# A graph layer on one core: ScalarE builds the last selection matrices, window columns are loaded by fours, bulk places move, one bias product per bank

**Trace summary.** How to read it: one execution, slowest core, us unless ns; L and a number is a source line. 1 busy time by engine, 2 the same in 40 slices (tenths; PEclk the granted TensorE clock), 3 DMA queues, 4 the chain that set the end, 5 groups by cost and what they waited for, 6 DMA issues and landing times. The chain is left out here.

```text
span 2704.1 us, 54160 instructions
## 1 busy us (share of the span) xinstructions
PE 2226.7 (82%) x12062; PEld 1745.0 (65%) x12062; DVE 1899.5 (70%) x4557; ACT 1406.1 (52%) x2232; POOL 1676.1 (62%) x1608
## 2 busy tenths in 40 slices
PE   5587677777787888888888888889999999968766
PEld 4465555655565676667676666777777777746545
DVE  7275676877765777777777767777777777746588
ACT  5476455665666455655655555556666665510012
POOL 1447676777777776776766656667777777740000
PEclk9798888999988999999999999999999999989988
DMA  8837685434434666665555666666666666548734
GB/s 276 219 87 226 213 286 165 156 127 154 129 126 130 212 192 206 197 202 186 183 177 168 210 210 200 200 217 199 201 199 194 203 194 200 178 150 231 216 104 131
DMA packets 371577, 503.89 MB, mean 186 GB/s; under 512 B 69201, under 2 KB 295153, under 8 KB 371474
## 3 DMA queue, kind: packets, MB, share of 16 engines
q1 hardware_dynamic: 281474, 277.54, 35.3%
q0 software_dynamic: 76272, 211.67, 23.5%
q10 hardware_dynamic: 13728, 13.67, 1.6%
HBM read 313.34 MB, written 189.37 MB: 186 GB/s over the span
## 5 line engine op out<-in xcount | busy, mean ns | idle before, releaser
L662 POOL DMA_INDIRECT by_node<-work,target x784 | 834.5, 1064 | 376.8 <-issue 218.9
L648 POOL DMA_INDIRECT work<-hn_tab,dst_c x784 | 820.2, 1046 | 273.3 <-issue 227.5
L972 PE MATMUL z3a<-a_p,f_p 128*128 128x512 f32 x1176 | 403.2, 452 | 40.0 <-DVE a_p L1274 39.9
L1274 DVE TENSOR_TENSOR a_p<-stage,a_p 128x512 fp32r<-128x512 f32 x392 | 264.1, 690 | 201.5 <-ACT a_p L775 153.6
L953 PE MATMUL wa<-f_p,a_p 128*128 128x256 f32 x2352 | 388.7, 315 | 0.0
L792 ACT ACTIVATE stage<-z3a,fb_sb 128x512 f32<-128x512 f32 x196 | 134.8, 688 | 455.4 <-PE z3a L972 455.4
L953 PE MATMUL wb<-f_p,a_p 128*128 128x256 f32 x2352 | 354.3, 297 | 0.0
L953 PEld LDWEIGHTS wa<-f_p,a_p 128*128 128x128 f32 x2352 | 340.6, 210 | 11.9 <-issue 2.2
L972 PE MATMUL z3b<-a_p,f_p 128*128 128x512 f32 x1176 | 341.2, 399 | 0.0
L953 PEld LDWEIGHTS wb<-f_p,a_p 128*128 128x128 f32 x2352 | 310.6, 193 | 15.1
L972 PEld LDWEIGHTS z3a<-a_p,f_p 128*128 128x128 f32 x1176 | 225.3, 197 | 142.5 <-issue 65.8
(11 more groups left out here) (194 smaller groups left out, 3928.0 us busy)
## 6 DMA issues: line engine op xcount, KB each, us to landing
x_sb<-by_node SPq DMA_DIRECT2D x264, 528.0 KB
work<-dist SPq DMA_DIRECT2D x196, 128.0 KB
work<-env_d SPq DMA_DIRECT2D x196, 128.0 KB
by_node<-zeros SPq DMA_DIRECT2D x126, 132.0 KB, 3.0
by_node<-zeros SPq DMA_DIRECT2D x8, 1716.0 KB, 18.5
by_node<-zeros SPq DMA_DIRECT2D x4, 3300.0 KB, 28.2
by_node<-zeros SPq DMA_DIRECT2D x49, 264.0 KB
work<-hn_tab,dst_c POOLq DMA_INDIRECT x784
```

Source lines behind the costliest of these rows:

```text
L648: pool.indirect_dma_start(out=hn_g[q][j // 2][:, (j % 2) * HID:(j % 2 + 1) * HID], out_offset=None, in_=hn_tab, in_offset=bass.IndirectOff ...
L662: pool.indirect_dma_start(out=by_node, out_offset=bass.IndirectOffsetOnAxis(ap=target[q][:, j:j + 1], axis=0), in_=mrow[q][:, j, :], in_of ...
L972: i = nc.tensor.matmul(z3[m][:], f2_p[wi][:, kk, m * P:(m + 1) * P], a2_p[c1][ai][:, kk, :], start=kk + term == 0, stop=kk + term == 3)
L1274: V.tensor_tensor(a2_p[k % 2][1][:, m, :], a2[m], a2_p[k % 2][0][:, m, :].bitcast(F32), ALU.subtract).then_inc(done, 1)
```

**Timings so far.**

| what | value |
|---|---|
| time, median of 3 runs | 2694.7 us (2691.38 to 2702.92) |
| the profiled execution's own time, and its span | 2705.84 us, 2704.1 us |
| TensorE busy | 2226.7 us (82%) |
| VectorE busy | 1899.5 us (70%) |
| GpSimd busy | 1676.1 us (62%) |
| ScalarE busy | 1406.1 us (52%) |
| mean granted TensorE clock | 0.942 |

**Reference program.**

```python
h = relu(layernorm(x))                                  # 6250 x 256
env = 0.5 * (cos(d * pi / 10) + 1) * (d < 10)
rbf = exp(-0.5 * ((d[:, None] - centers) / (abs(widths) + 1e-5)) ** 2)   # 64 a edge
r = silu((rbf * env[:, None]) @ rbf_w1 + rbf_b1) @ rbf_w2 + rbf_b2
W = silu(r @ filt_w1 + filt_b1)
W = silu(W @ filt_w2 + filt_b2) @ filt_w3 + filt_b3     # 256 a edge
msg = (h[dst] @ node_w + node_b) * W
agg = segment_sum(msg, src, num_segments=6250)
h = h + agg
out = layernorm(h) * ln_g + ln_b
return x + out * sigmoid(out @ gate_w + gate_b)
```

**Change tried.** In the last sums, the selection matrix is no longer built by one VectorE comparison but by ScalarE: a copy of the row numbers to floats, four squares of (column - row), and relu(1 - square). Six quads are in flight there instead of three, and the last part has 57 quads instead of 69, since its windows are aligned to one tile instead of two; each tile is added by itself. The columns of a quad's four tiles are loaded by one call without checks instead of one checked load a tile. Bulk places move: part 2 takes six pairs a round in rounds 14 to 16 and two a round in rounds 17 to 20, part 3 two a round in rounds 21 to 33 (before: part 2 two a round from round 14 to 26, part 3 three a round from 27 to 35). In the filter's last layer one bias product of 512 columns opens a bank instead of two of 256. The first two node groups are normalised one by one, small weights come earlier, and fewer first clears go through GpSimd.

```diff
-ALIGN = (P, P, P, 2 * P)
-QUADS = (69, 69, 57, 69)
+ALIGN = (P, P, P, P)
+QUADS = (69, 69, 57, 57)
...
-SPARE = (N_TILES + 5 * NB) * P
+SPARE = (N_TILES + 4 * NB) * P
...
+DEEP = 2 * RING
...
-N_POOL_ZERO = 21
+N_POOL_ZERO = 17
+SP_ZERO = 16
...
-BULK = {1: (UNROLLED, 3), 2: (HALF_WAY, 2), 3: (FIRST[2], 3)}
+BULK = ((1, UNROLLED, 3, 0, 9), (2, HALF_WAY, 6, 0, 3), (2, PH_IT, 2, 18, 4), (3, PH_IT + 4, 2, 0, 13))
...
+        ph += [work[:, i * 4 * ROW:(i + 1) * 4 * ROW].rearrange("p (t c) -> p t c", t=4) for i in range(DEEP - RING)]
+        OFF = 4 * ROW * (DEEP - RING)
+        off = work[:, OFF:OFF + 4 * P].rearrange("p (t n) -> p t n", t=4)
+        row_f = [work[:, OFF + 4 * P + 4 * i:OFF + 4 * P + 4 * i + 4] for i in range(2)]
...
-            for b in range(N_POOL_ZERO, NB):
-                first = sp.value_load(zero_a[0:1, b:b + 1], min_val=0, max_val=SPARE - P)
-                sp.dma_start(by_node[bass.ds(first, P), :], zeros[:]).then_inc(zero_var, 16)
...
+            def clear_first(which):
+                for b in which:
+                    first = sp.value_load(zero_a[0:1, b:b + 1], min_val=0, max_val=SPARE - P)
+                    sp.dma_start(by_node[bass.ds(first, P), :], zeros[:]).then_inc(zero_var, 16)
...
+            clear_first(range(N_POOL_ZERO, N_POOL_ZERO + SP_ZERO))
...
-                    if ALIGN[g] == P:
-                        sp.dma_start(by_node[bass.ds(first, P), :], zeros[:]).then_inc(later_var[g - 1], 16)
-                    else:
-                        sp.dma_start(by_node[bass.ds(first, 2 * P), :].rearrange("(a p) c -> p a c", p=P),
-                                     zeros_n.to_broadcast([P, 2, ROW])).then_inc(later_var[g - 1], 16)
+                    sp.dma_start(by_node[bass.ds(first, P), :], zeros[:]).then_inc(later_var[g - 1], 16)
...
+            clear_first(range(N_POOL_ZERO + SP_ZERO, NB))
...
+            for i in range(RING, DEEP):
+                load(Q_FIRST[3] + i - RING, i)
+            for i in range(RING):
+                sp.wait_ge(seg_ready, 4 * (Q_FIRST[3] - RING + i + 1))
+                load(Q_FIRST[3] + RING + i, i)
...
-            for i in range(RING):
-                sp.wait_ge(seg_ready, 4 * (Q_FIRST[3] - RING + i + 1))
-                load(Q_FIRST[3] + i, i)
-            with sp.Fori(0, QUADS[3] // RING - 1) as it:
-                for i in range(RING):
-                    sp.wait_ge(seg_ready, it * (4 * RING) + 4 * (Q_FIRST[3] + i + 1))
-                    load(it * RING + Q_FIRST[3] + RING + i, i)
+            with sp.Fori(0, QUADS[3] // DEEP - 1) as it:
+                for i in range(DEEP):
+                    sp.wait_ge(seg_ready, it * (4 * DEEP) + 4 * (Q_FIRST[3] + i + 1))
+                    load(it * DEEP + Q_FIRST[3] + DEEP + i, (i + RING) % DEEP)
+            for i in range(QUADS[3] % DEEP):
+                first = QUADS[3] // DEEP * DEEP + i
+                sp.wait_ge(seg_ready, 4 * (Q_FIRST[3] + first - DEEP + 1))
+                load(Q_FIRST[3] + first, (first + RING) % DEEP)
...
-                    act.wait_ge(nrm_ready, g // 2 + 1)
+                    act.wait_ge(nrm_ready, BATCH_OF[g] + 1)
...
-                    if isinstance(g, int) and g == N_GROUPS + 1:
+                    if isinstance(g, int) and g == N_GROUPS - 1:
...
+            IN_LOOP = Q_FIRST[3] // RING
...
+            def row_of(m, i, n):
+                slot = (i + RING) % DEEP
+                act.wait_ge(ph_in[slot], 16 * (n + 1 + (IN_LOOP if slot < RING else 0)))
+                act.sem_inc(act_pass, 1)
+                act.activation(row_f[i % 2], ph[slot][:, :, HID].bitcast(I32), ACT.Copy).then_inc(row_ready, 1)
...
+            def last_pick_of(m, i, n, more=True):
+                act.wait_ge(row_ready, m + 1)
+                act.wait_ge(last_pick, m + AHEAD)
+                act.sem_inc(act_pass, 1)
+                for e in range(4):
+                    o = act.activation(off[:, e, :], iota_f[:], ACT.Square, bias=row_f[i % 2][:, e:e + 1], scale=-1.0)
+                o.then_inc(off_ready, 1)
+                if more:
+                    row_of(m + 1, (i + 1) % DEEP, n + (i + 1) // DEEP)
+                act.wait_ge(off_ready, m + 1)
+                act.wait_ge(seg_ready, 4 * m + 4 * (Q_FIRST[3] - RING + 1))
+                act.sem_inc(act_pass, 1)
+                act.activation(pick[i % RING], off, ACT.Relu, bias=1.0, scale=-1.0).then_inc(last_pick, 1)
...
+            act.sem_inc(last_pick, AHEAD)
+            row_of(0, 0, 0)
+            with act.Fori(0, QUADS[3] // DEEP) as it:
+                for i in range(DEEP):
+                    last_pick_of(it * DEEP + i, i, it)
+            for i in range(QUADS[3] % DEEP):
+                last_pick_of(QUADS[3] // DEEP * DEEP + i, i, QUADS[3] // DEEP, i + 1 < QUADS[3] % DEEP)
...
-                if isinstance(g, int) and g == N_GROUPS - 1:
+                if isinstance(g, int) and g == N_GROUPS - 3:
...
-            def sums(tile, q, e, slot, bank, new_quad, behind, together=False):
-                if new_quad:
-                    pe.wait_ge(pick_ready, q + 1)
+            def sums(tile, e, slot, bank, behind):
...
                     pe.wait_ge(add_ready, tile + (2 - behind + AHEAD))
-                half = 0 if together else e % 2
-                nc.tensor.matmul(bank[:, half * HID:(half + 1) * HID], pick[slot][:, e, :], ph[slot][:, e, 0:HID],
-                                 start=not together or e % 2 == 0, stop=not together or e % 2 == 1).then_inc(seg_ready, 1)
+                nc.tensor.matmul(bank[:, e % 2 * HID:(e % 2 + 1) * HID], pick[slot % RING][:, e, :], ph[slot][:, e, 0:HID],
+                                 start=True, stop=True).then_inc(seg_ready, 1)
...
                             i, e = (6 * k + j) // 4, (6 * k + j) % 4
-                            sums(tile_of(n, k, j) - e % 2, quad(n, i), e, i % RING, sum_bank[(3 * k + unit) % 2], j == 0 or e == 0, 4)
+                            if j == 0 or e == 0:
+                                pe.wait_ge(pick_ready, quad(n, i) + 1)
+                            sums(tile_of(n, k, j) - e % 2, e, i % RING, sum_bank[(3 * k + unit) % 2], 4)
...
                     wait_past(pe, msg_ready, t * 2 - 5 + pair)
+                    nc.tensor.matmul(wps[pair][:], ones_bf[:], bias_parts[:, 0:1, :].to_broadcast([96, 2, HID]), start=True, stop=False)
                     for i2 in range(2):
...
                         o = wps[pair][:, i2 * HID:(i2 + 1) * HID]
-                        nc.tensor.matmul(o, ones_bf[:], bias_parts[:, 0, :], start=True, stop=False)
                         for kk in range(2):
...
                                 i = nc.tensor.matmul(o, a3_p[c2][ai][:, kk, tile * P:(tile + 1) * P], f3_p[wi][:, kk, :],
-                                                     start=False, stop=kk + term == 3)
+                                                     start=False, stop=i2 + kk + term == 4)
                     i.then_inc(w_ready, 1)
...
-            def last_sums(first, together):
-                for i in range(RING):
-                    for e in range(4):
-                        tile = (first + i) * 4 + e
-                        sums(tile - e % 2, first + i, e, i, last_bank[(4 * i + e) // 2], e == 0, 12, together)
...
-            last_sums(Q_FIRST[3] - RING, False)
-            with pe.Fori(0, QUADS[3] // RING) as it:
-                last_sums(it * RING + Q_FIRST[3], True)
+            def last_sums(first, slot):
+                for e in range(4):
+                    tile = first * 4 + e
+                    sums(tile - e % 2, e, slot, last_bank[(4 * slot + e) // 2 % 6], 12)
...
+            for i in range(RING):
+                pe.wait_ge(pick_ready, Q_FIRST[3] - RING + i + 1)
+                last_sums(Q_FIRST[3] - RING + i, i)
+            with pe.Fori(0, QUADS[3] // DEEP) as it:
+                for i in range(DEEP):
+                    pe.wait_ge(last_pick, it * DEEP + i + 1 + AHEAD)
+                    last_sums(it * DEEP + Q_FIRST[3] + i, (i + RING) % DEEP)
+            for i in range(QUADS[3] // DEEP * DEEP, QUADS[3]):
+                pe.wait_ge(last_pick, i + 1 + AHEAD)
+                last_sums(Q_FIRST[3] + i, (i + RING) % DEEP)
...
-            COUNTED = (0, 14, 32, NB)
...
-            def two_groups(p):
...
-                for g in (2 * p, 2 * p + 1):
+            COUNTED = (0, 0, 14, 32, NB)
...
+            def batch(i, gs):
...
+                for g in gs:
...
-                    stats(hg[g], (g % 2) * G_T, g % 2)
-                if p == 3:
+                    stats(hg[g], (g - gs[0]) * G_T, g == gs[-1])
+                if i == 4:
...
-                wait_past(ve, h_ready, 2 * p - 2)
-                both = slice(p % 2 * 2 * G_T, (p % 2 + 1) * 2 * G_T)
-                moments(2 * G_T, st_all[:, both], rstd_all[:, both], p * LN_STEPS)
-                V.scalar_tensor_tensor(shift_all[:, both], st_all[:, both, 0], -1.0, rstd_all[:, both], ALU.mult, ALU.mult).then_inc(nrm_ready, 1)
```

(108 more changed lines are left out.)

**Estimate beforehand.** VectorE's in-order stream was taken to pace edge rounds with bulk places, GpSimd's transfers those without; 2695 - 63 (edge stage) - 41 (last sums) - 10 (start) = 2581 us, range 2535 to 2635.

**Effect.** Change in run time: -4.6%.

The changed kernel takes 2572.1 us (median of 4 runs, 2568.1 to 2576.6) against 2696.9 us before (median of 4 runs beside them): a ratio of 0.9537, 95% interval 0.9508 to 0.9567. The forecast was 2581 us with a range of 2535 to 2635 us. The profiled execution has a span of 2566.5 us against 2704.1 us, 137.6 us less.

The account below looks back on a forecast made before the run.

Parts of the forecast that it names:

- The edge stage: Rounds with bulk places: a shorter VectorE stream takes about 19 us off before 1350 us and 56 us up to 1800 us.
- three crowded rounds: Edge stage, the three rounds that now carry six pairs of bulk places: they give back some 12 us, leaving net 63 us.
- "issue": VectorE's in-order stream with bulk places: half of the sums wait 10.1 us for issue in 300 us.
- The floor: Edge stage without bulk places: GpSimd's indirect transfers, eight per chunk, take 10.9 us a chunk, with TensorE 96% busy.
- two bias products put back: Filter's last layer: one bias product instead of two (0.3 us each) helps TensorE, but GpSimd's pace stays; counted as nothing.
- The last sums: Twelve quads fewer save 29 us; ScalarE's compare and six loads in flight, 57 quads at 2.2 us, save 12 us more.
- The start: Beginning of the kernel: the finer start was put at 10 us.

**Why the prediction came true, and where its sum did not.**

**The outcome.** The main cause of the 125 us is that the window columns are loaded four at a time without checks. With one checked load a tile put back and all else as changed the kernel took 2728.5 us, 0.9% more than before the change; those loads alone, added to the kernel before, took 2627.7 us, 74 us less than it (2701.9 us in the runs beside these two). With the last part of 57 quads added as well it was 2609.5 us, 96 us less; the remaining 30 us or so came with the rest of the change, above all with ScalarE's comparisons and the reordered start.

**The edge stage: the mechanism was right, the credit was spread.** The prediction said that VectorE's in-order stream sets the pace of the rounds with bulk places (11.7 us a chunk, 47 us a round, with two calls of the place computation a round; 12.7 us, 51 us, with three) and that GpSimd's 32 indirect transfers a round, 10.9 us a chunk or some 44 us, are the floor below it. That held: GpSimd waited 71.0 us for VectorE's target rows in nine rounds before and 0.6 us after, and rounds 17 to 35 fell by 93.6 us, where 75 us were forecast. But the prediction put this down to two things at once, fewer places in the stretch and the loads by fours, and allowed 11.2 us a chunk, 44.8 us a round. With the loads alone rounds with three calls already took 44 to 46 us. With the places put back where they were the changed kernel took 2568.5 us, within the spread of the 2572.1 us of the whole change: rounds 17 to 35 got 8.1 us longer and rounds 9 to 16 8.2 us shorter. So the moved places earned nothing in sum; the loss forecast for the three crowded rounds with six calls instead of two (12 us) was near the measured one of 8 to 9 us.

**Why a load that hardly shows costs so much.** An add of a tile takes 0.42 us on VectorE. In the last sums one started every 1.0 us with a checked load in front of it, every 0.63 us with one unchecked load for four: 0.37 us an add, no instruction of which counts as busy. The trace has these instructions: 307 ns to load one register, 345 ns for four, and 190 and 23 ns for the check of one, so that some 0.21 of the 0.37 us belong to the check (an estimate from these records; no run parts the two). A round has 24 adds, which by that rate is up to 9 us of VectorE's queue a round, part of it hidden behind other operations. A second cost came with the checked loads: in the rounds with three calls VectorE stood some 4 us a round behind its loop's branch, 32.2 us of the stretch in which GpSimd waited 71.0 us, just before it wrote the rows that GpSimd waited for. That stop is in no round with sums of the kernels with the loads by fours; why it comes is open. The prediction saw 10.1 us of "issue" in front of half the adds in 300 us and gave the loads no price of their own; the stop it did not see.

**The floor.** Where GpSimd paces, a shorter stream on TensorE gave nothing: two bias products put back took 2570.0 us, no effect, as forecast. Rounds without places even lost 6.7 us in twelve; 6.6 us of loss came with the loads alone, but what of the loads lengthens GpSimd's rounds stays open. The mean indirect transfer grew from 1046 to 1067 ns (gathers) and from 1064 to 1084 ns (scatters). The Trainium skill's page "SBUF — State Buffer" (SBUF: two separate sides) says that GpSimd cannot write the descriptors of its DMAs while a VectorE operation in a two-port mode holds the port pair that they share. No run here takes apart whether that is at work; a busier VectorE alone does not explain it, since in the rounds without places VectorE was busy for 342.7 of 470 us before and 330.8 of 470 us after while the gathers went from 1062 to 1093 ns.

**The last sums: a term sized at 41 us that measured 20.** The prediction took the 2.4 us a quad of before, subtracted twelve quads (29 us) and another 0.2 us for each of the remaining 57, by ScalarE's pace of an estimated 2.2 us a quad. ScalarE did go at 2.24 us a quad where nothing held it. The step that failed is that it would set the pace: a quad now has four adds instead of two, since tiles of a window no longer come in pairs, and VectorE's queue paces them at 2.5 us a quad (143.3 us for 57, against 163.6 us for 69). With the 57 quads alone on the kernel before, four checked adds a quad took 4.1 us and the last sums 233.5 us, 70 us more than before; the kernel took 2751.0 us. The smaller part is a gain only together with the cheap loads. ScalarE's comparisons do help: with 57 quads and the loads by fours but the comparison of 0.69 us on VectorE, three quads in flight, the last sums took 166.7 us, 23 us more than with ScalarE's and six.

**A gain that the prediction did not have.** The last part's smaller array also halves what is cleared of it in rounds 2 to 5 (1716 KB a round instead of 3300 KB). The small loads of edge targets are issued by the same engine as these clears; VectorE's wait for them fell from 38.1 to 16.8 us, and rounds 4 to 8 got 21.9 us shorter. With 57 quads alone they got 18.7 us shorter (246.8 to 228.1 us).

**The start.** Forecast 10 us, measured 18.7 us up to round 4. The three kernels measured that kept the old start were within 2 to 4 us of the kernel before there, so some 15 us belong to the reordered start; which of its parts does it was not tried.

**Why the total came out.** 2581 us forecast, 2572.1 us measured: the edge stage gave some 19 us more than forecast, the clears 19 to 22 us and the start 9 us that were not counted, and the crowded rounds cost 3 us less, against 21 us less from the last sums and 7 us lost in the rounds without places. That the sum lay only 9 us off is in part luck, since misses of 20 us stand on both sides. The rest is the spread of the runs: the two profiled executions lie 137.6 us apart and the medians 125 us.

**What to carry to other kernels.**

Price a register load by the distance between the starts of the instructions behind it, not by the busy time or the idle time that the profile calls issue: here 0.37 us a checked load, and with what else came with such loads 74 us in a kernel. Look at the end of a loop's body too: a stop of 4 us a round stood there that no operation's time shows. Before shortening one engine, read what waits for it: the wait of GpSimd for VectorE's targets (71.0 us in nine rounds) showed where the gain of the edge stage lay, and GpSimd's own pace its limit. When a change halves a shared table or an array, also look at what fills or clears it earlier, and at the small and urgent loads that the same engine issues.

**What was unexpected of the hardware.**

A checked register load in front of each VectorE operation costs as much as most of the operation: adds of 0.42 us started every 1.0 us with it and every 0.63 us without. The Trainium skill's page "DMA: Bandwidth & Descriptors" (Latency and other measured facts) gives a `tensor_load` a floor of about 600 ns and says that the compiler unrolls such loads four times to spread it. Loading by fours agrees with that in direction, but the floor does not hold here: the trace has 918 such loads of one register from SBUF at 307 ns and 252 of four at 345 ns (medians).

A branch at the end of a loop can stop an engine for 4 us: VectorE stood 3.5 to 4.4 us behind it in eight rounds of the kernel before and 3.9 to 5.0 us in twelve of the changed kernel with checked loads, against at most 0.3 us in their other rounds with sums. What decides which loops are hit is open.

A comparison of 0.69 us can be nearly free in the same stream: with checked loads the last sums took 233.5 us with it on VectorE and 224.6 us with it on ScalarE, 0.16 us a quad, because VectorE ran it while its queue worked on the next load; with cheap loads the same move was worth 23 us.
